# Local attention over 128 folded keys in place of 256

### What is the reference?

```python
BSZ, T, D, H, WIN, N = (2, 512, 256, 16, 128, 64)
scores = jnp.einsum('bhqd,bhkd->bhqk', q, k) / jnp.sqrt(jnp.float32(DH))
diff = i[:, None] - i[None, :]
allowed = (diff >= 0) & (diff < WIN)
scores = jnp.where(allowed, scores, -jnp.inf)
attn = jax.nn.softmax(scores, axis=-1)
ao = jnp.einsum('bhqk,bhkd->bhqd', attn, v)
```

### What was edited?

The scores of both key blocks are written without a mask. One masked copy in PSUM then puts, per query, the earlier block's score in place of each later key of its own block, which leaves 128 columns; in the first eight slots it puts -1e30 there. Maxima, exponentials, scaling, transposes and their copy work on 128 columns a head. The values are the folded probabilities times the own block's values, plus the masked folded probabilities times the difference of the two blocks' values; GpSimd makes the differences once a pass and the masked probabilities (`pT_wrapped`) in 24 slots. `pT` gets four buffers in place of two. The mask matmuls go, and a filler matmul of 256 columns stands in each slot. VectorE scales in twelve slots in place of eight.

```diff
...
 LAG_T, LAG_P = 3, 5
-MASKED_TWICE = range(14), range(4)
+LOADED = (KB,) * 32, (KB,) * 32
 ROWS = 32
-NORMALISED_ON_DVE = (5, 8, 11, 14, 19, 27, 30, 31)
+NORMALISED_ON_DVE = (8, 10, 12, 14, 16, 19, 20, 23, 25, 27, 28, 31)
 MIXED_ON_POOL = 2
...
         cols, b1, a, half, ident, window = (consts[:, lo:hi] for lo, hi in zip(ends, ends[1:]))
+        later_key = window[:, 0:P].bitcast(mybir.dt.int32).unsqueeze(1).to_broadcast([P, 2, P])
+        earlier_query = window[:, P:KB].unsqueeze(1).to_broadcast([P, 2, P])
         eps = sb("eps", [P, T])
-        identb = sb("identb", [P, P], BF16)
-        maskb = sb("maskb", [P, 2, KB], BF16)
+        never = sb("never", [P, 1])
         carrier = sb("carrier", [P, 1])
...
         nmax = sb("nmax", [P, 4, 2])
-        prob = sb("prob", [P, 4, 2, KB])
-        pT = sb("pT", [P, 2, 2, 2, P])
+        prob = sb("prob", [P, 4, 2, P])
+        pT = sb("pT", [P, 4, 2, P])
+        pT_wrapped = sb("pT_wrapped", [P, 2, 2, P])
+        v_step = sb("v_step", [P, T - 1, H1, DH1])
         psum = sb("psum", [P, 4, 2])
...
-        def keys_of(i):
-
-            return slice(0 if i else P, KB)
+        def earlier(n):
+
+            return s_ps[:, n % 2, :, 0:P]
+
+        def own(n):
+
+            return s_ps[:, n % 2, :, P:KB]
...
-        def blocks_of(i):
-
-            return range(0 if i else 1, 2)
-
...
-            keys_ = keys_of(n // PAIRS1)
-            p = prob[:, n % 4, :, keys_]
-            return eng.tensor_tensor(p, p, inv[:, n % 4].unsqueeze(2).to_broadcast([P, 2, KB])[:, :, keys_], ALU.mult)
+            p = prob[:, n % 4]
+            return eng.tensor_tensor(p, p, inv[:, n % 4].unsqueeze(2).to_broadcast([P, 2, P]), ALU.mult)
...
+            def value_steps(it):
+
+                pool.wait_ge(vg_ready, (it + 1) * T)
+                after(pool, pv_done, it * NS)
+                nc.gpsimd.tensor_tensor(v_step[:], v[:, 0:T - 1, :, 0:DH1], v[:, 1:T, :, 0:DH1], ALU.subtract).then_inc(v_step_ready, 1)
+
+            def wrapped(it, n):
+
+                if n < PAIRS1:
+                    return
+                G = it * NS + n
+                pool.wait_ge(pT_ready, G + 1)
+                after(pool, pv_done, G - 1)
+                nc.gpsimd.tensor_tensor(pT_wrapped[:, n % 2], pT[:, n % 4], earlier_query, ALU.mult).then_inc(wrapped_ready, 1)
+
...
             def body(it):
-                for n in range(NS):
-                    normalise(it, n)
+                value_steps(it)
+                for n in range(NS + 2):
+                    if n < NS:
+                        normalise(it, n)
+                    wrapped(it, n - 2)
                     if n in (4, 7, 10, 13):
...
-                i = n // PAIRS1
                 G = it * NS + n
...
                 for h in range(2):
-                    last = nc.scalar.activation(prob[:, n % 4, h, keys_of(i)], s_ps[:, n % 2, h, keys_of(i)], ACT.Exp, bias=nmax[:, n % 4, h:h + 1],
+                    last = nc.scalar.activation(prob[:, n % 4, h], own(n)[:, h], ACT.Exp, bias=nmax[:, n % 4, h:h + 1],
                                                 accum_out=psum[:, n % 4, h:h + 1])
...
-                i = n // PAIRS1
-                b = blocks_of(i)
                 G = it * NS + n
...
-                after(act, pv_done, G - 1)
-                nc.scalar.copy(pT[:, n % 2, :, b[0]:2], t_ps[:, n % 2, :, b[0]:2]).then_inc(pT_ready, 1)
+                after(act, pv_done, G - 3)
+                nc.scalar.copy(pT[:, n % 4], t_ps[:, n % 2, 0]).then_inc(pT_ready, 1)
...
-                i = n // (H1 // 2)
                 G = it * NS + n
                 dve.wait_ge(s_ready, G + 1)
+                link(nc.vector.copy_predicated(own(n), later_key, earlier(n) if n >= PAIRS1 else never[:].unsqueeze(1).to_broadcast([P, 2, P])))
                 after(dve, exp_ready, G - 3)
-                nc.vector.tensor_reduce(nmax[:, n % 4], s_ps[:, n % 2, :, keys_of(i)], AX.X, ALU.max, negate=True).then_inc(max_ready, 1)
+                nc.vector.tensor_reduce(nmax[:, n % 4], own(n), AX.X, ALU.max, negate=True).then_inc(max_ready, 1)
...
-            nc.vector.tensor_copy(identb[:], ident)
-            nc.vector.tensor_copy(maskb[:], window.unsqueeze(1).to_broadcast([P, 2, KB])).then_inc(const_ready, 1)
+            link(nc.vector.memset(never[:], -1e30))
             for c in range(DC):
...
                     pe.wait_ge(k4_ready, it * PAIRS1 + 2 * (n // 2) + 2)
-                if G == 0:
-                    pe.wait_ge(const_ready, 1)
                 if n == 0:
...
                 keys_ = slice(max(i - 1, 0) * P, (i + 1) * P)
-                if n in MASKED_TWICE[it]:
-                    nc.tensor.matmul(s_ps[:, n % 2], identb[:], maskb[:], start=True, stop=False, skip_group_check=True)
-                nc.tensor.matmul(s_ps[:, n % 2, :, keys_of(i)], identb[:], maskb[:, :, keys_of(i)], start=True, stop=False, skip_group_check=True)
+                if LOADED[it][n]:
+                    nc.tensor.matmul(s_ps[:, n % 2].rearrange("p h k -> p (h k)")[:, 0:LOADED[it][n]], wqk[0][:, 0, 0:P], wqk[0][:, 0, 0:LOADED[it][n]], start=True, stop=True)
+                into = slice(0 if i else P, KB)
                 r4 = slice(j % 2 * 4 * DH1, (j % 2 + 1) * 4 * DH1)
...
                     slot = 2 * (j // 2) + h
-                    last = nc.tensor.matmul(s_ps[:, n % 2, h, keys_of(i)], q4[r4, slot, i * P:(i + 1) * P], k4[r4, slot, keys_], start=False, stop=(h == 1), skip_group_check=True)
+                    last = nc.tensor.matmul(s_ps[:, n % 2, h, into], q4[r4, slot, i * P:(i + 1) * P], k4[r4, slot, keys_], start=True, stop=True)
                 last.then_inc(s_ready, 1)
...
-                i = n // PAIRS1
                 G = it * NS + n
...
                 for h in range(2):
-                    for b in blocks_of(i):
-                        last = nc.tensor.transpose(t_ps[:, n % 2, h, b], prob[:, n % 4, h, b * P:(b + 1) * P], ident)
+                    last = nc.tensor.transpose(t_ps[:, n % 2, 0, h], prob[:, n % 4, h], ident)
                 last.then_inc(t_ready, 1)
...
                         after(pe, aolo_ready, it * T + i - 1)
+                if i:
+                    pe.wait_ge(wrapped_ready, it * (NS - PAIRS1) + n - PAIRS1 + 1)
+                if n == PAIRS1:
+                    pe.wait_ge(v_step_ready, it + 1)
                 for h in range(2):
                     g, quarter = divmod(head_of(j, h), P // ROWS)
-                    for b in blocks_of(i):
-                        last = nc.tensor.matmul(oT[i][quarter * ROWS:(quarter + 1) * ROWS, g], v[:, i - 1 + b, head_of(j, h)], pT[:, n % 2, h, b], start=(b == blocks_of(i)[0]), stop=(b == 1))
+                    last = nc.tensor.matmul(oT[i][quarter * ROWS:(quarter + 1) * ROWS, g], v[:, i, head_of(j, h)], pT[:, n % 4, h], start=True, stop=(i == 0))
+                    if i:
+                        last = nc.tensor.matmul(oT[i][quarter * ROWS:quarter * ROWS + DH1, g], v_step[:, i - 1, head_of(j, h)], pT_wrapped[:, n % 2, h], start=False, stop=True)
                 last.then_inc(pv_done, 1)
...
     q, k = np.arange(P)[:, None], np.arange(P)[None, :]
-    window = np.concatenate([np.where(k > q, 0, -1e30), np.where(k <= q, 0, -1e30)], 1).astype(f32)
+    window = np.concatenate([k > q, q > k], 1).astype(f32)
     return dict(
...
```

More of the change, by code:

```diff
@@ L1622, in attn1_phase @@
         y_ps = s_ps[:].rearrange("p s h k -> p (s h) k")
-        const_ready = sem("const_ready")
         v_cleared = sem("v_cleared")
+        v_step_ready = sem("v_step_ready")
+        wrapped_ready = sem("wrapped_ready")
         var_ready = sem("var_ready")
```

### What did one profiled run look like?

One profiled execution on the slowest core, in us unless ns is written; L12 is line 12 of the kernel. 1 busy time (PEld: TensorE's weight loads), 2 busy tenths in 40 slices (PEclk: granted clock), 3 DMA queues, 4 the chain that ended last, 5 costly groups with the idle time before them and its releaser, 6 DMA issues. The chain is left out here.

```text
span 759.2 us, 19815 instructions; the slowest of 8 cores (749.2 to 759.2 us)
## 1 busy us (share of the span) xinstructions
PE 654.3 (86%) x8323; PEld 524.2 (69%) x8323; DVE 485.8 (64%) x1066; ACT 353.7 (47%) x763; POOL 256.1 (34%) x275
## 2 busy tenths in 40 slices
PE   3668889989997867988976899998999999789897
PEld 2556778878886756877864656676856667768786
DVE  3577767766767665798785575475366554356865
ACT  3456443543453213543431477753477753435321
POOL 2466433234222003331366065634045630123100
PEclk7767778877899997999998999999999999879999
DMA  8443111322111006700000000000000040000000
GB/s 193 96 107 78 45 45 44 80 59 51 45 45 32 15 5 193 242 1 1 1 1 0 0 2 2 1 1 1 0 1 2 2 172 1 0 1 0 5 25 28
DMA packets 12440, 30.79 MB, mean 41 GB/s; under 512 B 1984, under 2 KB 6848, under 8 KB 11584
## 3 DMA queue, kind: packets, MB, share of 16 engines
q1 hardware_dynamic: 12352, 29.53, 14.5%
HBM read 19.03 MB, written 2.10 MB: 28 GB/s over the span
## 5 line engine op out<-in xcount | busy, mean ns | idle before, releaser
L1710 POOL TENSOR_TENSOR c_prob<-c_prob,c_inv 128x512 f32<-128x512 f32 (+1 forms) x48 | 44.5, 931 | 83.9 <-DVE c_inv L2063 83.7
L1864 ACT ACTIVATE c_prob<-c_s_ps,c_nmax 128x256 f32<-128x256 f32 (+1 forms) x128 | 56.3, 447 | 31.6 <-DVE c_nmax L2055 31.3
L1001 POOL TENSOR_TENSOR a_swap<-a_swap,a_consts 128x512 f32<-128x512 f32 x16 | 26.7, 1666 | 129.1 <-DMA a_swap<-a_raw 129.1
L2055 DVE TENSOR_REDUCE c_nmax<-c_s_ps 128x2 f32<-128x512 f32 (+1 forms) x64 | 39.8, 622 | 43.7 <-PE c_s_ps L2306 43.5
L76 PE MATMUL a_w_ps<-a_xT_hi,a_wqk_hi 128*128 128x256 f32 x128 | 44.5, 348 | 8.8 <-ACT a_raw L1055 6.3
L77 PE MATMUL a_w_ps<-a_xT_hi,a_wqk_lo 128*128 128x256 f32 x128 | 41.2, 322 | 0.0
L78 PE MATMUL a_w_ps<-a_xT_lo,a_wqk_hi 128*128 128x256 f32 x128 | 41.0, 320 | 0.0
L2323 PE MATMUL c_t_ps<-c_consts,c_prob 128*128 128x128 f32 x224 | 38.4, 288 | 0.0
L76 PEld LDWEIGHTS a_w_ps<-a_xT_hi,a_wqk_hi 128*128 128x128 f32 x128 | 30.2, 236 | 10.8 <-issue 6.5
L1054 ACT ACTIVATE a_expo<-a_w_ps 128x512 f32<-128x512 f32 x32 | 19.3, 603 | 38.4 <-PE a_w_ps L78 34.9
L1458 PE MATMUL a_w_ps<-a_v,a_pT 32*32 32x64 f32 x1024 | 20.2, 234 | 19.7 <-ACT a_v L1032 16.7
(11 more groups left out here) (383 smaller groups left out, 2162.0 us busy)
## 6 DMA issues: line engine op xcount, KB each, us to landing
a_swap<-a_raw SPq DMA_DIRECT2D x64, 128.0 KB, 2.4
b_wgu_raw<-ffn_wgu_d SPq DMA_DIRECT2D x9, 256.0 KB, 3.1
a_wqk_raw<-attn_wqk_d SPq DMA_DIRECT2D x4, 512.0 KB, 8.2
c_w_raw<-attn_w SPq DMA_DIRECT2D x2, 1024.0 KB, 16.8
d_wgu_raw<-ffn_wgu_d SPq DMA_DIRECT2D x1, 2048.0 KB, 8.6
b_wd_raw<-ffn_wd_d SPq DMA_DIRECT2D x1, 1152.0 KB, 6.4
a_wv_raw<-attn_wv_d SPq DMA_DIRECT2D x2, 512.0 KB, 14.1
a_wo_raw<-attn_wo_d SPq DMA_DIRECT2D x2, 512.0 KB, 4.8
```

What stands on the lines that cost most here:

```text
L1001: nc.gpsimd.tensor_tensor(q_sw, q_sw, table(sin), ALU.mult)
L1710: return eng.tensor_tensor(p, p, inv[:, n % 4].unsqueeze(2).to_broadcast([P, 2, KB])[:, :, keys_], ALU.mult)
L1864: last = nc.scalar.activation(prob[:, n % 4, h, keys_of(i)], s_ps[:, n % 2, h, keys_of(i)], ACT.Exp, bias=nmax[:, n % 4, h:h + 1], accum_o ...
L2055: nc.vector.tensor_reduce(nmax[:, n % 4], s_ps[:, n % 2, :, keys_of(i)], AX.X, ALU.max, negate=True).then_inc(max_ready, 1)
```

### What were the times without the change?

| | |
|---|---|
| time, median of 3 runs (range) | 755.37 us (754.84 to 760.64) |
| the profiled execution: time, span of its slowest core | 761.2 us, 759.2 us |
| TensorE, weight load busy | 86%, 69% of the span |
| VectorE, ScalarE, GpSimd busy | 64%, 47%, 34% |
| first pass's slots, second pass's slots, about | from 432 to 495 us, from 557 to 613 us |
| granted TensorE clock in both | 1.00 |

### What was predicted before the run?

TensorE was taken to set the pace in the two attention loops, with other engines limiting the gain: 48 x 0.25 = 12 us less, 2 us given back, sum 10 us less, so 745 us, range 735 to 758.

### Did it help?

New time over old: 1.0413, so slower.

The changed kernel takes 786.75 us (median of 4 runs, 785.5 to 792.51) against 758.0 us before (4 runs, one more than above): ratio 1.0413, 95% interval 1.0374 to 1.0451, so 4.1% slower. Times are medians over all runs, while ratios compare only runs in which no die as a whole was slowed, so a ratio can differ a little from the quotient of two medians.

What follows compares the result with a forecast made beforehand.

Steps and rivals of the forecast that it cites:

- could then turn a slot in about 1.5 us: Last 24 slots of each pass: TensorE, with two transposes and part of the mask gone, needs 1.5 us instead of 1.9.
- 48 slots would give 19 us: Last 24 slots of both passes: the saving if TensorE alone set the pace; the other engines leave 12 us.
- the forecast of 10 us: Whole kernel: 12 us less in 48 slots, 2 us given back in the first eight slots of the passes.
- The mean slot of the last 24 of a pass: Attention loops: mean slot taken as 1.65 us against 1.9, so 48 x 0.25 = 12 us less.
- GpSimd's 1.4 us: GpSimd's work per slot: normalising half the elements, a product of about 0.61 us, bias and mix work.
- the masked copy at 0.45 us: New VectorE instruction in each slot, estimated at 0.45 us from the 0.43 us of a 128x256 reduce.
- the masked product at 0.61 us: Product added on GpSimd at about 0.61 us, which the value matmuls then wait for.
- the maxima at 0.43: VectorE's own reduce in each slot shrinks from 0.69 to 0.43 us.
- The 2 us given back in the first eight slots: First eight slots of each pass: VectorE, already full with key copies, also gets the masked copy; 2 us over both passes.
- The way to slower that was named: Masked copy nearer 0.9 us in the scores-maximum-exponential chain: slot 2.05 us, kernel about 763; slower by over 1% had 0.16.

### Why was the prediction wrong?

The prediction was 745 us, 735 to 758, with 0.60 on faster and 0.16 on slower. Measured: 786.75 us.

**The main cause is TensorE's clock.** The two attention loops are told here by their "way", the time from the first of the 64 slots' maxima on VectorE to the last. The prediction said that two of four transposes and half of the mask matmul go, that TensorE "could then turn a slot in about 1.5 us", and that 48 slots would give 19 us, of which others leave 12. The first part is right: with the clock at 1.00 the slot's own matmuls take 1.57 us and not 1.9. It has no term for the clock: steps that were read at a granted clock of 1.00 were carried over as they were. That is the step that failed: the matmuls taken out were also what kept the clock up. In the changed kernel the granted clock fell to 0.50 on every core in both passes, for 75 to 96 us of the way, and the slot's work then took 2.86 us. The way grew from 179.5 us to 205.3 to 211.2 us. With filler matmuls added to the changed kernel until the clock held on all cores (1024 columns in the first 14 slots of a pass, 512 in the others), it took 761.57 us, ratio 1.0049, with a way of 182.5 us. And with the second mask matmul taken out of 18 slots of the kernel before, and nothing else, that kernel became 13.7 us slower: in the profiled execution the four cores that lost the clock had a way of 192.3 to 193.9 us, the four that kept it one of 176.6 to 176.7 us.

The missing matmuls are not all of it. With the masked copy taken out of the changed kernel and its small fillers left, five of eight cores had a way of 191.6 to 193.1 us, between the 179.5 us of before and the 205.3 us and more of the change. And with filler matmuls as many as the masks were (two of 512 columns in the first 14 slots of the first pass and the first 4 of the second, one elsewhere), six of eight cores lost the clock in the second pass with the copy, and without it none did beyond some 3 us at its start. So the longer chain of a slot helps to lose the clock; how much of the 28.75 us is due to it and how much to the matmuls was not separated.

The old kernel's code named the matter: it masked 18 slots twice, though the first of the two masks has no effect on the result. The prediction did not ask what these second masks are for. A matmul without an effect on the result, in a kernel with a clock line full of nines, had to be asked what else it does.

By the Trainium skill (TensorE: Matmul & The Clock Gate, section A second HAM failure mode: psum-queue depth-cycling), short idles of TensorE between groups of matmuls, if frequent enough, can throw its clock back and forth between the two levels. The traces here agree in part: in the changed kernel no wait of TensorE in the first pass's slots is over 1.0 us long, and the clock falls; but in its long spells it then stays low for 30 us or more. No run here shows that such waits alone are the cause: with the larger fillers the clock held on all cores, and core 0 still had a wait of 0.7 us there.

**The expected gain at full clock was mis-sized too**, and this would have missed the forecast of 10 us by itself. The mean slot of the last 24 of a pass was to go down by 0.25 us. In the stretch of the changed kernel where the clock was back at 1.00, ten slots from the 21st maximum of the first pass to the 31st took 20.99 us on core 5, as these two rows of its timeline show:

```profile
473.84 0.42 DVE L2073 TENSOR_REDUCE c_nmax<-c_s_ps 128x2 f32<-128x256 f32 x1
...
494.83 0.42 DVE L2073 TENSOR_REDUCE c_nmax<-c_s_ps 128x2 f32<-128x256 f32 x1
```

and 21.79 us on core 3 before (the pauses in brackets are VectorE's, for TensorE):

```profile
471.69 0.69 DVE L2055 TENSOR_REDUCE c_nmax<-c_s_ps 128x2 f32<-128x512 f32 x1 [0.83 <-PE c_s_ps L2306]
...
493.48 0.69 DVE L2055 TENSOR_REDUCE c_nmax<-c_s_ps 128x2 f32<-128x512 f32 x1 [0.89 <-PE c_s_ps L2306]
```

That is 0.08 us a slot. Without the masked copy, and with the change's small fillers, the same ten slots took 19.50 us on the one core that held the clock there:

```profile
464.71 0.42 DVE L2072 TENSOR_REDUCE c_nmax<-c_s_ps 128x2 f32<-128x256 f32 x1 [0.34 <-PE c_s_ps L2320]
...
484.21 0.42 DVE L2072 TENSOR_REDUCE c_nmax<-c_s_ps 128x2 f32<-128x256 f32 x1 [0.54 <-PE c_s_ps L2320]
```

That is 0.23 us a slot less than before, nearly the forecast. So 0.15 of the missing 0.17 us a slot comes with the copy, which the prediction priced rightly but took to be hidden under TensorE's time. Slots that take in the output projection go down from 2.72 to 2.39 us, with the copy or without; slots behind them, where GpSimd has the mixing of the outputs as well as its two instructions a slot, go up with it (the 21st from 2.15 to 2.64 us, the 23rd from 1.90 to 2.29). One such slot on TensorE of core 5 of the changed kernel:

```profile
480.19 0.50 PE L2321 MATMUL c_s_ps<-c_k,c_q 64*128 64x256 f32 x2
480.89 0.44 PE L2336 MATMUL c_t_ps<-c_consts,c_prob 128*128 128x128 f32 x2 [0.21 <-POOL c_prob L1713]
481.58 0.42 PE L2358 MATMUL c_o_ps<-c_pT,c_v 128*32 128x128 f32 x4 [0.25 <-POOL c_pT_wrapped L1790]
```

and GpSimd in the same stretch, one instruction behind the other:

```profile
478.68 0.73 POOL L1804 TENSOR_TENSOR c_y<-c_t,c_y 128x256 f32<-128x256 f32 x1
479.49 0.73 POOL L1810 TENSOR_TENSOR stream<-c_y,stream 128x256 f32<-128x256 f32 x1
480.18 0.66 POOL L1713 TENSOR_TENSOR c_prob<-c_prob,c_inv 128x256 f32<-128x256 f32 x1
480.80 0.63 POOL L1790 TENSOR_TENSOR c_pT_wrapped<-c_pT,c_consts 128x256 f32<-128x256 f32 x1
```

The transposes start 0.70 us after the scores, where 0.43 is their step without a wait, and the values 0.69 us after the transposes, where 0.36 is: 0.6 us lost in this slot. The prediction spread GpSimd's 1.4 us evenly over the slots, under TensorE's time; it comes in lumps, and behind the masked copy they are no longer hidden. The copy's part at full clock is 4.3 us over both passes with fillers as many as the masks were (177.1 to 177.4 us of way without it, 181.5 us with it).

What the change would take at full clock with its own small fillers no run shows, as none held the clock. An estimate: the larger fillers cost 2.7 us from the 9th to the 21st maximum of both passes (23.64 and 23.05 us against 21.84 and 22.19, both without the copy), and 0.5 us in the ten and eleven slots behind (21.22 and 22.79 us against 20.99 and 22.50, both with it); the first eight slots are left out. The 182.5 us of way with the clock held everywhere would then be some 179 us, or less by what the fillers cost in the first eight slots, as against 179.5 before: near even, and not the 10 us less of the forecast.

**Right or nearly so:** the masked copy at 0.45 us (425 ns measured), the masked product at 0.61 us (644 ns), the maxima at 0.43 (424 ns). The 2 us given back in the first eight slots came near for another reason. With fillers as many as the masks were and the clock at 1.00, those slots took 15.4 and 14.6 us in the two passes, against 14.2 and 13.1: 2.7 us back. But without the copy, which was the reason given, they still took 15.41 and 14.25 us; the copy's part is 0.4 us, and the nearness of the number is luck. What the rest is was not separated.

**The way to slower that was named** had a masked copy of 0.9 us in the chain and 763 us. Its condition did not come: the copy takes 425 ns. The changed kernel without the copy still took 786.89 us, set by one core, and 825.6 us in a second run; its other seven cores had spans of 744.5 to 764.9 us.

**Open:** which cores fall. With the fillers as many as the masks were, two cores went through the first slots of the second pass in equal steps and only one fell. Why the clock falls on one core and not on another with the same work was not found; what was shown is that more filler makes it fall on fewer: of 16 (eight cores, two passes) all 16 had a long spell at 0.50 with 256 columns a slot, 15 with 512, 6 with fillers as many as the masks were, and none with 1024 in the first 14 slots of both passes.

### What carries over to other kernels?

Where TensorE is full at a granted clock of 1.00, look for matmuls that exist only to keep it full before counting a saving there, and give the loss of the clock a chance and a price in the forecast: here 12 to 17 us for one fall, more than the 10 us that were forecast as gain. After a change that takes matmuls from a stretch, read the clock of that stretch on all cores before anything else, as the busy share doesn't show it. Judge the change itself by a run in which the clock is held, and count what holding it costs.

### What did the runs show of the hardware?

Once low, the clock here stayed low though TensorE showed no pause. Core 5 of the changed kernel showed 10.00 of 10.00 us busy at 0.50 in three stretches in a row, and came back to 1.00 where the output projections put six more matmuls of 256 columns into each of two slots:

```profile
468.00:470.00 2.00, 2.00 (x13) 1.39 (x13) 0.54 (x3) 1.07 (x5) 0.92 (x2) 0.50 0.00 0
470.00:472.00 2.00, 2.00 (x11) 1.45 (x12) 0.31 (x1) 0.59 (x1) 0.32 (x1) 0.64 0.00 0
472.00:474.00 2.00, 2.00 (x21) 1.35 (x21) 1.51 (x6) 1.07 (x5) 0.94 (x2) 1.00 0.00 0
```

So a stretch can run at either level with the same program: in one execution of the kernel before with 18 matmuls fewer, four cores stayed at 1.00 throughout the slots and four had some 38 to 41 us at the lower level. The Trainium skill (TensorE: Matmul & The Clock Gate, section What's actually happening) has the gate set by how busy the engine has been of late, with the lower level for idle and the higher for busy. The rise in the heavier slots fits that; the 30 us of full busy time at 0.50 do not, if busy is read from the profile's rows: a row that shows TensorE fully busy does not tell at which level it runs.
